# Three job moves in a slot schedule, and a layer norm applied by another engine

## The diff under test

Three things change in the attention stage. In the slot list y0, y1 trade places with t0, t1 (slots 5 to 8 of 0 to 43), w0 trades with k1 (slots 18 and 19), and n2 goes from slot 39 to slot 33, the next slot after score piece 32; the jobs from w4 to o3 thereby take other banks of the three. The copy of n2's row into qs is issued at the end of the step that makes it, not in the step behind it. The layer norm is applied by VectorE as (r - mean) * root, four tensor_scalar of 128x256, at the end of slot 18's jobs, instead of ScalarE's four activations in slot 19; GpSimd no longer makes -mean and -mean * root.

```diff
-SLOTS = """c0 c1 kc v0,n3 v1 t0 t1 y0 y1 q0 s0 k0 s1 p0 s2 p1 s3,n0 q1 k1 w0 vc w1 w2 w3,o0 n1,s4 r0 o1 s5 r1
-           s6 - s7 - - w4 w5 w6,o2 w7 r2,o3 n2 r3 - - -""".split()
+SLOTS = """c0 c1 kc v0,n3 v1 y0 y1 t0 t1 q0 s0 k0 s1 p0 s2 p1 s3,n0 q1 w0 k1 vc w1 w2 w3,o0 n1,s4 r0 o1 s5 r1
+           s6 - s7 - n2 w4 w5 w6,o2 w7 r2,o3 - r3 - - -""".split()
...
-        small = n.sb("small", [P, 5, QT])
-        mhalf, lnv, lnr, less, shift = (small[:, i, :] for i in range(5))
+        mhalf, lnv, lnr = (n.sb(s, [P, QT]) for s in ("mhalf", "lnv", "lnr"))
...
                 if shown("n3", b):
-                    place_max(b, par, 2)
                     place_max(b, par, 3)
...
                     place_max(b + 1, 1 - par, 1)
+                    place_max(b + 1, 1 - par, 2)
...
-            def layernorm(b):
-                act.wait_ge(lnr_set, 2 * b + 2)
-                for q in range(QT):
-                    act.activation(r[:, q, :], r[:, q, :], ACT.Identity, bias=shift[:, q:q + 1],
-                                   scale=lnr[:, q:q + 1]).then_inc(x2_set, 1)
...
-                    if u == P1_SLOT + 4 and shown("p1", b):
-                        layernorm(b - 1)
...
-            layernorm(B - 1)
...
             def ln_root(b):
                 pool.wait_ge(aggr, QT * (b + 1))
-                wait(pool, lnr_set, 2 * b)
                 settle(pool, pool_settled)
                 pool.tensor_scalar(lnv[:], mv[:, :, 1], 1.0, LN_EPS, ALU.mult, ALU.add).then_inc(lnv_set, 1)
-                pool.tensor_scalar(less[:], mv[:, :, 0], -1.0, 0.0, ALU.mult, ALU.add).then_inc(lnv_set, 1)
-                pool.wait_ge(lnv_set, 2 * b + 2)
+                pool.wait_ge(lnv_set, b + 1)
                 wait(pool, x2_set, QT * b)
                 pool.tensor_tensor(lnr[:], lnv[:], mhalf[:], ALU.pow).then_inc(lnr_set, 1)
-                pool.wait_ge(lnr_set, 2 * b + 1)
-                pool.tensor_tensor(shift[:], less[:], lnr[:], ALU.mult).then_inc(lnr_set, 1)
...
+            def layernorm(b):
+                dve.wait_ge(lnr_set, b + 1)
+                for q in range(QT):
+                    dve.tensor_scalar(r[:, q, :], r[:, q, :], mv[:, q, 0:1], lnr[:, q:q + 1],
+                                      ALU.subtract, ALU.mult).then_inc(x2_set, 1)
...
+                    if u == P1_SLOT + 3 and shown("p1", b):
+                        layernorm(b - 1)
...
+            layernorm(B - 1)
```

More of the change, by code:

```diff
@@ L1637, in job @@
                         dve.wait_ge(*clear("p1", b))
-                        wait(dve, lnv_set, 2 * b)
+                        wait(dve, lnv_set, b)
                         for q in range(QT):
```

## The computation

```python
att = jnp.einsum('bhqd,bhkd->bhqk', q, k) * scale
att = jnp.where(causal[None, None], att, -jnp.inf)
y = jnp.einsum('bhqk,bhkd->bhqd', jax.nn.softmax(att, axis=-1), v)
attc = jnp.einsum('bhqd,bhkd->bhqk', qc, kc) * scale
y = y + jnp.einsum('bhqk,bhkd->bhqd', jax.nn.softmax(attc, axis=-1), vc)
y = y.transpose(0, 2, 1, 3).reshape(x.shape[0], T, C)
return y @ Wp + bp
...
m = jnp.mean(x, axis=axis, keepdims=True)
v = jnp.var(x, axis=axis, keepdims=True)
return (x - m) / jnp.sqrt(v + eps)
```

## The kernel as it stood

| | |
|---|---|
| median of 3 runs | 2288.38 us (2285.79 to 2291.64) |
| the profiled execution's own time | 2291.64 us |
| its span | 2289.9 us |
| TensorE busy over the span | 2048.0 us (89%) |
| VectorE, ScalarE, GpSimd busy | 1522.0 (66%), 1167.6 (51%), 885.2 us (39%) |
| 1200 to 1400 us, in the attention stage: TensorE, VectorE, ScalarE, GpSimd busy of 200 us | 192.74, 151.57, 122.01, 77.33 us |
| granted TensorE clock there | 1.00 |
| waits of TensorE that the profile names, 1000 to 1900 us | 17.1 us for row maxima (38 times, at most 0.7), 7.0 us for cut weights on GpSimd, 2.9 us for context scores on VectorE |

### One profiled run, no edit

How to read it: one execution, slowest core, us unless ns; L and a number is a source line. 1 busy time by engine, 2 the same in 40 slices (tenths; PEclk the granted TensorE clock), 3 DMA queues, 4 the chain that set the end, 5 groups by cost and what they waited for, 6 DMA issues and landing times. The chain is left out here.

```text
span 2289.9 us, 39871 instructions
## 1 busy us (share of the span) xinstructions
PE 2048.0 (89%) x13056; PEld 1418.3 (62%) x13056; DVE 1522.0 (66%) x2697; ACT 1167.6 (51%) x2311; POOL 885.2 (39%) x1308
## 2 busy tenths in 40 slices
PE   6886958999999984899999999999999999977998
PEld 5665847777787773555666656665566655534554
DVE  6897433556555543777777777777777777733776
ACT  6774233333433322356656565565666565554554
POOL 3444623454544533133443333433334343332232
PEclk9998979999999997999999999999999999988999
DMA  3444020221112115443334434344342444111222
GB/s 111 136 143 141 0 70 32 75 73 66 53 64 73 55 65 109 87 103 85 91 66 104 106 85 101 68 100 99 95 102 66 90 99 96 27 60 47 92 73 74
DMA packets 104480, 187.91 MB, mean 82 GB/s; under 512 B 27800, under 2 KB 77848, under 8 KB 98184
## 3 DMA queue, kind: packets, MB, share of 16 engines
q1 hardware_dynamic: 104328, 185.97, 30.7%
HBM read 110.07 MB, written 58.79 MB: 74 GB/s over the span
## 5 line engine op out<-in xcount | busy, mean ns | idle before, releaser
L1689 DVE TENSOR_REDUCE at_mneg<-at_ps_s 128x1 f32<-128x384 f32 (+3 forms) x704 | 438.4, 636 | 133.4 <-PE at_ps_s L1325 132.8
L1462 ACT ACTIVATE at_pt<-at_ps_w 128x512 f32<-128x512 f32 x640 | 375.9, 598 | 240.9 <-PE at_ps_w L1336 240.8
L1552 POOL TENSOR_SCALAR_AFFINE_SELECT at_pt<-at_pt 128x256 f32<-128x256 f32 (+1 forms) x640 | 231.4, 364 | 594.5 <-ACT at_pt L1462 592.0
L1324 PE MATMUL at_ps_s<-at_ks,at_qs 96*128 96x128 bf16 (+3 forms) x1024 | 259.7, 306 | 55.4 <-DVE at_mneg L1689 32.7
L1336 PE MATMUL at_ps_w<-at_qs,at_ks 97*128 97x512 bf16 (+3 forms) x1024 | 243.7, 300 | 7.0 <-ACT at_pt L1462 4.8
L1324 PEld LDWEIGHTS at_ps_s<-at_ks,at_qs 96*128 96x128 bf16 x1024 | 86.2, 99 | 250.7 <-DVE at_mneg L1689 137.8
L856 POOL TENSOR_TENSOR ml_m_lo<-ml_m,ml_m_hi 112x512 fp32r<-112x512 f32 x96 | 132.6, 1382 | 253.4 <-ACT ml_m_hi L784 253.3
L803 ACT ACTIVATE ml_gl<-ml_ps_g 112x512 f32<-112x512 f32 x96 | 57.4, 598 | 277.5 <-PE ml_ps_u L125 277.5
L1352 PE MATMUL at_ps_o<-at_pt,at_val 128*32 128x512 f32 (+3 forms) x2048 | 166.7, 444 | 13.6 <-POOL at_pt L1552 13.3
L1325 PE MATMUL at_ps_s<-at_mask,at_ident 128*128 128x128 bf16 (+2 forms) x704 | 173.6, 247 | 0.0
L1336 PEld LDWEIGHTS at_ps_w<-at_qs,at_ks 97*128 97x128 bf16 x1024 | 88.4, 98 | 65.5 <-ACT at_pt L1462 21.7
(11 more groups left out here) (237 smaller groups left out, 5669.4 us busy)
## 6 DMA issues: line engine op xcount, KB each, us to landing
parts_d<-at_parts SPq DMA_DIRECT2D x64, 384.0 KB, 2.5
at_ks<-parts_d SPq DMA_DIRECT2D x192, 128.0 KB, 7.4
at_qs<-parts_d SPq DMA_DIRECT2D x32, 384.0 KB, 4.9
pj_xin<-in_x SPq DMA_DIRECT2D x16, 512.0 KB, 5.1
gate_d<-pj_zc SPq DMA_DIRECT2D x16, 512.0 KB, 2.6
xv_all<-pj_turned_xv SPq DMA_DIRECT2D x16, 512.0 KB, 4.1
ml_turned_y<-xv_all SPq DMA_DIRECT2D x16, 512.0 KB, 3.4
ml_x<-gate_d SPq DMA_DIRECT2D x16, 512.0 KB, 4.3
```

Of the source, the lines that this page charges most:

```text
L1324: pe.matmul(out[:, i, :], qs[par][0:ROWS, h, toks], ks[par][0:ROWS, h, 0:(qt + 1) * P], start=i == 0, stop=False)
L1462: act.activation(pt[u % RING][:], ps_w[u % 2][:], ACT.Exp, scale=SCALE).then_inc(exped, 1)
L1552: pool.affine_select(out=diag, in_=diag, compare_op=ALU.is_ge, fill=0.0, base=0, pattern=pattern, channel_multiplier=-1).then_inc(cut, 1)
L1689: dve.tensor_reduce(mneg[:, g, h0 % HG:h0 % HG + count, qt], view_score(ps_s[s % 2], qt, count), AX_X, ALU.max, negate=True).then_inc(maxe ...
```

## Measured

New time over old: 1.0128, so slower.

| | before | after |
|---|---|---|
| median | 2288.26 us (2285.79 to 2291.64, 4 runs) | 2316.89 us (2316.38 to 2319.52, 4 runs) |
| ratio | 1 | 1.0128, 95% interval 1.0111 to 1.0143 |
| profiled execution's own time, its span | 2291.64, 2289.9 us | 2313.56, 2311.8 us |
| period of one sequence in the steady part | 70.70 us | 72.93 us |
| attention stage, first transpose of x to first transpose of the feed forward | 862.9 to 2073.2: 1210.3 us | 858.0 to 2094.9: 1236.9 us |

The change makes the kernel 28.6 us slower. The period is the distance of one wait from the same wait one sequence on: 1289.47 and 1360.17 us before, 1219.10 and 1292.03 us after. It grew by 2.23 us, at the same clock.

The account below looks back on a forecast made before the run. TensorE, in order and busy 192.7 of 200 us, was taken to bound the attention stage. +1.3, +1.2 and -0.9 make about +1.6 us for some 15 sequences, +24, less 1 at the end: 2288 + 23 = 2311 us, range 2290 to 2323.

Parts of the forecast that it names:

- the two orders: Attention stage: q0 waits for VectorE to clear t1, +1.3 us; n2 waits for piece 32's reduction, +1.2 us, each per sequence.
- the copy of n2's row hastens nothing: Attention stage: copying the row earlier was to gain nothing, as no wait of TensorE on it shows.
- The gain: Slots 18 to 20: w0 before k1 and the norm's move to VectorE were together to save 0.9 us a sequence.
- the price of the norm on VectorE: Slot 18: four passes of 128x256 were to take about 1.4 us on an engine that idles there.
- The swap's gain: Slots 18, 19: w0 before k1 lets VectorE reduce piece 18 without waiting for k1's clearing, ending a 0.70 us wait.
- the 0.70 us wait: TensorE's wait ahead of score piece 20, which was to go even with the layer norm added to VectorE.
- the norm's leaving ScalarE: ScalarE loses 2.06 us, said to be off the path except for some 0.2 us of late weights.
- The ends: At the attention stage's end the norm's shorter chain was to give back about 1 us.
- The way in which the time was to end on the other side: VectorE's queue rearranges, clearing t1 and piece 32 before TensorE asks: about 2273 us; chance of faster 0.13.

## Review

### Why the prediction was right, and where one term was off

The forecast was 2311 us, slower, with a range of 2290 to 2323. Measured were 2316.89 us, against 2288.26.

1. **The main cause is the two orders.** The prediction said that q0 (a projection of x), whose input t1 (the transpose of x) now comes one slot before it, must wait for ScalarE's copy and VectorE's subtraction, +1.3 us a sequence, and that n2 (the transpose of a group's row maxima), placed right behind the score piece that it needs, must wait for its reduction, +1.2 us. Both waits stand in the trace, 1.17 and 1.38 us each. With t0, t1 put back ahead of y0, y1 the kernel took 2295.75 us and the period of a sequence fell by 1.42 us; with n2 put back it took 2297.07 us and the period fell by 1.23 us; with both put back it took 2276.56 us, 40 us less than the changed kernel and 11 us less than the kernel before.

2. **That the copy of n2's row hastens nothing was right as far as the traces go**: no wait of TensorE on that transfer shows, before or after. It was not undone alone.

3. **The gain was over-sized: -0.9 us a sequence forecast, -0.40 us measured** (period 70.30 us with both orders put back, against 70.70). The step that failed is the price of the norm on VectorE. The prediction took 1.4 us, from sums over the same shape; in slot 18 the four passes take 2.50 us. So the wait ahead of the score piece behind them did not go but grew, from 0.70 to 1.05 us. The 1.4 us hold for passes that run alone: at the stage's end, in the same slot but with no tensor_tensor of GpSimd beside them, they take 1.37 us, and 1.63 us beside GpSimd's cuts of weights. What the sum left out is the third engine. A sequence costs 1.42 + 1.23 - 0.40 = 2.25 us, where 1.3 + 1.2 - 0.9 = 1.6 us was forecast; 0.50 of the missing 0.65 us is this term, the rest the two waits, each a little longer than forecast. With both orders put back and the norm moved five slots down, the passes took 1.46 us, that wait went, the period was 69.46 us and the kernel took 2268.08 us. So the gain could be 1.2 us a sequence, more than was forecast, in another slot.

4. **The swap's gain was told as its own, and it hangs on the norm.** The prediction gave the swap of w0 and k1 (context weights, a projection) the whole end of the 0.70 us wait, and counted the norm's leaving ScalarE as worth only 0.2 us. With the swap alone in the kernel before, the time was the same (2282.30 us, ratio 0.9987, 0.9972 to 1.0002) and so was the mean period, 70.72 against 70.71 us: the 0.70 us wait was replaced by one of 1.41 us on the exponentials, held up by the norm's 2.06 us on ScalarE. With the norm put back on ScalarE in the changed kernel it took 2324.64 us, 8 us more. So in the steady part the swap is worth having only with the norm gone from ScalarE. What the moved norm is worth without the swap was not run.

5. **The ends give back more than the 1 us forecast.** Over the attention stage of the two traces the steady growth of 2.23 us, 15 times, would be 33 us, and 26.6 are seen. From the last transpose of y on it takes 13.7 us instead of 15.6, and from the first transpose to the first of y 170.4 instead of 173.4, part of which is only that y now comes two slots earlier. The step before the last grew by 0.6 us instead of 2.23 (67.01 us against 66.41, from the same wait one sequence before), and in what follows TensorE waits for ScalarE's exponentials in both kernels (10 times, 4.4 us in all after and 4.8 us before).

The way in which the time was to end on the other side, that VectorE clears t1 and piece 32 before TensorE asks because its queue rearranges itself, did not come about: where the orders stood, q0 waited 1.17 to 1.19 us and n2 1.38 us on the mean, whatever else was taken out. That VectorE as a whole had become too full is ruled out too: with both orders put back and the norm still there, the kernel is faster than before.

### What to carry to other kernels

In an in-order pipeline that one engine bounds, price each move of a job by the distance to its producer: count when the last engine of the chain clears it, and compare with the start of the consumer in its new place. Here a consumer placed one slot behind its producer cost 1.2 to 1.4 us, every sequence, and two such moves hid a gain that the rest of the same change had. Before giving work to another engine, look at what a third engine does in that very slot, not only at whether the receiver is idle.

### What the runs showed of the hardware

VectorE's tensor_scalar from SBUF to SBUF can take 0.95 us longer beside a GpSimd tensor_tensor of 1.17 us. The 64 passes of the changed kernel, and of the one with the norm in slot 23 (ns: least, median, most):

```profile
L1635 DVE TENSOR_SCALAR at_r<-at_r,at_mv,at_lnr x64: 400/486/1361, 1054.5 to 2093.4; 128x256 f32<-128x256 f32 x64
```

```profile
L1635 DVE TENSOR_SCALAR at_r<-at_r,at_mv,at_lnr x64: 398/407/497, 1063.7 to 2049.9; 128x256 f32<-128x256 f32 x64
```

In slot 18 one of the four passes takes up to 1361 ns; GpSimd's tensor_tensor of 1.17 us starts 0.37 us after the first of them. This holds for 13 of the 16 norms. The other three, two of them in the same slot, have no such operation of GpSimd beside them: no pass there takes over 0.50 us, and the four passes of a norm take 1.37, 1.63 and 1.38 us. In slot 23, beside affine selects of 0.41 to 0.45 us, none takes over 497 ns. The Trainium skill, "SBUF — State Buffer", section "Who interferes with whom", says that such an operation of VectorE can take a second pair of ports that it shares with GpSimd, and that whichever of the two comes later is blocked for the whole instruction of the other. The numbers beside the tensor_tensor are near that. Those beside the affine selects are not: a pass next to one takes 0.49 to 0.50 us instead of 0.40 to 0.41, and the select 0.45 us instead of 0.41, so neither stands still for the length of the other. The runs did not shorten GpSimd's tensor_tensor in place; that it is what stalls the pass rests on the 13 norms with it, the three without, and the run in another slot. That shared ports are the reason rests on the page alone; by itself a pass takes 0.41 us, as long as the sums of VectorE over the same shape (0.41 us).
